# Maxima over pairs of key chunks, and value products issued unit by unit, in the first attention of a two-layer block

**Profiler page.** The page is one execution under the profiler, slowest core; times in us unless marked ns, Lnnn a source line. Parts: engine busy times, 40 slices in busy tenths (PEclk is TensorE's granted clock), DMA queues, the critical chain, the costliest instruction groups (busy, mean ns, idle before and its releaser), DMA issues.

```text
span 403.5 us, 13809 instructions; the slowest of 8 cores (400.0 to 403.5 us)
## 1 busy us (share of the span) xinstructions
PE 379.8 (94%) x5970; PEld 287.4 (71%) x5970; DVE 298.1 (74%) x572; ACT 253.7 (63%) x477; POOL 165.7 (41%) x162
## 2 busy tenths in 40 slices
PE   6879899999989999889999999999999999999996
PEld 5458554555444586557888898888988867788886
DVE  5769786899926577987878878788787868767443
ACT  3653588678598545866767767677676658334442
POOL 2340130049970400339765764656546696000000
PEclk9989999999999999999999999999999999999999
DMA  8966133222000100410223013130131140000000
GB/s 195 191 117 144 56 106 107 80 93 69 4 2 3 42 2 20 127 43 2 106 44 96 21 35 106 42 103 12 38 108 42 47 165 3 2 0 2 2 2 26
DMA packets 14701, 24.25 MB, mean 60 GB/s; under 512 B 1275, under 2 KB 9852, under 8 KB 14628
## 3 DMA queue, kind: packets, MB, share of 16 engines
q1 hardware_dynamic: 14225, 23.09, 20.8%
q10 hardware_dynamic: 416, 0.28, 0.3%
HBM read 17.37 MB, written 0.26 MB: 44 GB/s over the span
## 4 chain that ended last, share of the span: by engine, by line
PE 73%; DVE 13%; ACT 5%; issue 4%; DMA 3%; POOL 0%; SPq 0%; ACTq 0%; DVEq 0%; POOLq 0%
PE bank L1184 57%; PE bank L1403 13%; DVE MX L898 8%; ACT PB L658 3%; DMA U<-W1H 2%; DMA U<-ctx_t 2%; PE bank L1190 1%; PE bank L1431 1%; DVE U L984 1%; DVE WQ L984 1%; ACT ACC L551 1%; PE bank L1568 0%; DVE CTL L840 0%; DVE R L879 0%; ACT R L592 0%
## 5 line engine op out<-in xcount | busy, mean ns | idle before, releaser
L898 DVE TENSOR_REDUCE MX<-bank 128x1 f32<-128x400 f32 (+1 forms) x256 | 133.5, 569 | 45.1 <-PE bank L1184 44.2
L658 ACT ACTIVATE PB<-bank 128x512 f32<-128x512 f32 (+1 forms) x208 | 120.8, 595 | 40.6 <-PE bank L1184 38.1
L530 POOL TENSOR_TENSOR ACC<-ACC,PB 128x512 f32<-128x512 f32 (+1 forms) x77 | 106.5, 1383 | 59.5 <-DVE ACC L969 32.0
L1184 PE MATMUL bank<-U 109*32 109x512 f16 (+2 forms) x920 | 71.9, 359 | 7.9 <-ACT PB L658 2.7
L1184 PEld LDWEIGHTS bank<-U 109*32 109x32 f16 x920 | 26.5, 96 | 36.4 <-ACT PB L658 16.2
L1403 PE MATMUL bank<-PB,U 128*32 128x256 f32 (+2 forms) x520 | 49.3, 380 | 0.2 <-ACT PB L658 0.2
L1403 PE MATMUL bank<-PB,R 128*64 128x256 f32 (+1 forms) x312 | 41.7, 380 | 0.0
L1184 PE MATMUL bank<-QA,R 128*64 128x256 f16 x312 | 39.7, 273 | 0.8 <-ACT PB L658 0.5
L1184 PE MATMUL bank<-QB,R 128*64 128x256 f16 x312 | 39.7, 272 | 0.0
L1184 PE MATMUL bank<-W1H,CTH 128*64 128x128 f16 (+2 forms) x338 | 37.2, 219 | 0.0
L1184 PE MATMUL bank<-W1L,CTH 128*64 128x128 f16 (+2 forms) x338 | 37.1, 219 | 0.0
(11 more groups left out here) (195 smaller groups left out, 762.9 us busy)
## 6 DMA issues: line engine op xcount, KB each, us to landing
S<-w SPq DMA_DIRECT2D x14, 512.0 KB, 4.7
R<-R SPq DMA_DIRECT2D x12, 200.1 KB, 3.1
U<-W1H SPq DMA_DIRECT2D x6, 200.1 KB, 4.8
U<-ctx_t SPq DMA_DIRECT2D x3, 400.0 KB, 8.3
R<-wk SPq DMA_DIRECT2D x2, 512.0 KB, 3.9
R<-wv SPq DMA_DIRECT2D x2, 512.0 KB, 3.2
WQ<-wq SPq DMA_DIRECT2D x2, 512.0 KB, 3.4
WO<-wo SPq DMA_DIRECT2D x2, 512.0 KB, 4.2
```

The lines of the kernel that those rows point to most:

```text
L530: nc.gpsimd.tensor_tensor(out=ACC[0:kr, n % 2, :], in0=ACC[0:kr, n % 2, :], in1=PB[0:kr, s % PR, :], op=ALU.add).then_inc(p_added, 1)
L658: nc.scalar.activation(PB[0:kr, s % PR, :], SBANK[s % 2][0:kr, :], ACT.Exp, scale=L.scale).then_inc(exp_done[l], 1)
L898: nc.vector.tensor_reduce(MX[:, i, qt, ch:ch + 1], MBANK[l][c % len(MBANK[l])][:, 0:w], axis=AX.X, op=ALU.max).then_inc(mx_reduced[l], 1)
L1184: last = mm(o[at:to], lhs[:, at:to], rhs, **flags)
```

**Old kernel.**

- median of three runs: 404.12 us
- the profiled execution's own time; its span on the slowest core: 405.29 us; 403.5 us
- busy over the span: PE, DVE, ACT, POOL: 379.8, 298.1, 253.7, 165.7 us
- 50 to 60 us: PE, DVE, ACT, POOL busy: 9.63, 8.72, 8.27, 3.66 us
- 70 to 80 us: 10.00, 8.60, 7.01, 0.00 us
- 100 to 110 us: 9.56, 9.72, 5.90, 9.34 us
- granted TensorE clock, 0 to 20, 20 to 30, and after 30 us: 1.00, 0.83, 1.00
- GpSimd, a quarter of a weight block (128x256): scaling, subtraction: 463 ns, 694 ns
- loads of the staged weights are issued at: 45.80, 56.62 us (keys), from 61.37 us (values)

**Task.**

```python
q, (k, v) = heads(layernorm(x) @ Wq + bq), heads(split(ctx @ Wkv + bkv))   # 16 heads x 16
scores = einsum('bhqd,bhkd->bhqk', q, k) / sqrt(16) - slope * abs(rel)     # 2048 x 1601 a head
out = softmax(scores, -1) @ v
x = x + tanh(g_xattn[0]) * (out @ Wo + bo)
x = x + tanh(g_ffn[0]) * quantised_linear(layernorm(x))
x = x + tanh(g_xattn[1]) * attention2(layernorm(x), ctx)                    # 16 heads x 64
x = x + tanh(g_ffn[1]) * two_of_eight_experts(layernorm(x))
```

**Change tried.**

- In the first attention a chunk is now two neighbouring groups of keys in two neighbouring banks. VectorE reduces both with one instruction (128 x 2 x 401), and there are 16 chunks to an iteration in place of 32. Two pairs of banks take turns, where four single banks did.
- The list of chunks runs over all units of all iterations, and chunks may be made in the iteration before the one that they were made in till now.
- The value products of unit s-2 are issued at unit s, in every unit. Before, units s-3 and s-2 were issued together in every second unit.
- GpSimd makes the high half of the second attention's weights too, in quarters, and does three of the four blocks ahead of the last two query pairs of the first attention.
- TensorE runs 24 products on nothing at the start (WARM_START), where it ran 13. The banks have new places.

```diff
@@ class Layer
-        self.chunks = heads * NT * NCH
+        self.group = group
+        self.chunks = heads * NT * NCH // group
...
-        starts = [sum(chunks[:u]) for u in range(self.units + 1)]
-        self.plan = [range(a, b) for a, b in zip(starts, starts[1:])]
+        self.plan, done = {}, 0
+        for s, count in enumerate(chunks):
+            last = self.chunks * (self.iters - 1)
+            self.plan[divmod(s, self.units)] = [divmod(c, self.chunks) for c in range(done, min(done + count, last))]
+            done += count
...
@@ Layer.weighed
+        if self.n == 0:
+            return range(s - LAG, s - LAG + 1) if s >= LAG else range(0)
         if u > LAG:
             return range(s - LAG - 1, s - LAG + 1) if u % 2 else range(0)
@@ program
-    L0 = Layer(0, 4, D0 ** -0.5 / KSCALE, [2, 2, 2, 2, 1, 0, 1, 0, 1, 2, 2, 2, 1, 2, 2, 2, 2, 2, 2, 2], 22, 4, 12)
+    maxima = [0, 2, 0, 1, 1, 1, 0, 1, 0, 1, 1, 1, 1, 1, 1, 0, 1, 1, 0, 1, 1, 0, 1, 1, 1, 1]
+    maxima += [1, 0, 1, 1, 0, 1, 0, 0, 1, 0, 1, 0, 0, 0, 0, 1, 1, 1, 1, 1, 1, 0, 1, 1, 1, 0]
+    maxima += [2, 0, 1, 1, 0, 1, 1, 0, 1, 0, 1, 0, 0, 1, 0, 1, 1, 0, 1, 1, 0, 0, 0, 0, 0, 0]
+    L0 = Layer(0, 4, D0 ** -0.5 / KSCALE, maxima, 22, 4, 12, 2)
...
-        BANK = [es.enter_context(nc.psum_tensor(f"bank{i}", [P, 512], F32)) for i in range(8)]
+        BANKS = es.enter_context(nc.psum_tensor("bank", [P, 8, 512], F32))
+        BANK = [BANKS[:, i, :] for i in (0, 1, 2, 4, 5, 6, 3, 7)]
...
-        MBANK = ([BANK[0], BANK[1], BANK[2], BANK[6]], BANK[0:2])
+        MBANK = ([BANKS[:, 2 * i:2 * i + 2, :] for i in range(2)], BANK[0:2])
...
-        WARM_START, WARM_NORM, WARM_HIGH = 13, 21, 3
+        WARM_START, WARM_NORM, WARM_HIGH = 24, 21, 3
@@ GpSimd
+            def split_w1(v, k):
+                pool.wait_ge(w1_loaded[v], 16 * KC)
...
+                for b in range(4):
+                    i = 4 * (2 * v + k) + b
+                    at = slice(256 * b, 256 * b + 256)
+                    nc.gpsimd.tensor_scalar(W1H[:, v, k, at], W1S[:, v, k, at], WSCALE, 0.0, ALU.mult, ALU.add).then_inc(w1_high, 1)
                     pool.wait_ge(w1_high, i + 1)
+                    nc.gpsimd.tensor_scalar(W1S[:, v, k, at], W1S[:, v, k, at], WSCALE, 0.0, ALU.mult, ALU.add).then_inc(w1_scaled, 1)
+                    pool.wait_ge(w1_scaled, i + 1)
+                    nc.gpsimd.tensor_tensor(out=W1L[:, v, k, at], in0=W1S[:, v, k, at], in1=W1H[:, v, k, at],
+                                            op=ALU.subtract).then_inc(w1_low, 1)
+
+            for p in range(2, PAIRS - 2):
+                queries0_rest(p)
+            for v, k in ((0, 0), (0, 1), (1, 0)):
+                split_w1(v, k)
+            for p in range(PAIRS - 2, PAIRS):
+                queries0_rest(p)
+            split_w1(1, 1)
@@ VectorE: chunk_max, and its loop
-                nc.vector.tensor_reduce(MX[:, i, qt, ch:ch + 1], MBANK[l][c % len(MBANK[l])][:, 0:w], axis=AX.X,
+                bank = MBANK[l][c % len(MBANK[l])]
+                scores, axis = (bank[:, :, 0:WMAX + 1], AX.XY) if l == 0 else (bank[:, 0:CHUNKS[part][1]], AX.X)
+                nc.vector.tensor_reduce(MX[:, i, qt, part:part + 1], scores, axis=axis,
                                         op=ALU.max).then_inc(mx_reduced[l], 1)
...
-                        if l == 0 and n == 1 and u >= L.turn_at:
-                            w1_to_high(*divmod(u - L.turn_at, KC))
@@ TensorE: chunk, and its loop
-                    last = tiled(32, o[:, 0:w], QP[0:TERMS, p, at], KP[0:TERMS, p, c0:c0 + w], start=True, stop=ch > 0)
-                    if ch == 0:
-
-                        last = tiled(32, o[:, P * qt:P * qt + P], XTAB[:, qt, j, :], IDP[:, p, :], start=False, stop=True)
+                    for x in range(2):
+
+                        ch = 2 * part + x
+                        c0 = WMAX * ch
+                        last = tiled(32, o[:, x, 0:WMAX + 1], QP[0:TERMS, p, at], KP[0:TERMS, p, c0:c0 + WMAX + 1],
+                                     start=True, stop=ch > 0)
+                        if ch == 0:
+
+                            last = tiled(32, o[:, x, P * qt:P * qt + P], XTAB[:, qt, j, :], IDP[:, p, :], start=False, stop=True)
...
-                        for c in L.plan[u] if n + 1 < L.iters else ():
-                            chunk(l, n + 1, c)
+                        for ahead, c in L.plan.get((n, u), ()):
+                            chunk(l, ahead + 1, c)
```

More of the change, by code:

```diff
@@ L33 @@
 NCH = len(CHUNKS)
+WMAX = (C - 1) // NCH
 WSCALE = 256.0
@@ L52, with __init__ @@
 class Layer:
-    def __init__(self, n, heads, scale, chunks, turn_at, den_at, out_at):
+    def __init__(self, n, heads, scale, chunks, turn_at, den_at, out_at, group):
         self.n = n
@@ L66, in __init__ @@
         self.out_at = out_at
-        starts = [sum(chunks[:u]) for u in range(self.units + 1)]
-        self.plan = [range(a, b) for a, b in zip(starts, starts[1:])]
+        self.plan, done = {}, 0
[3 more added lines that the diff above has]
+            done += count
+        assert done >= last
     def late(self, n):
@@ L95, in program @@
 def program(nc, a, out):
-    L0 = Layer(0, 4, D0 ** -0.5 / KSCALE, [2, 2, 2, 2, 1, 0, 1, 0, 1, 2, 2, 2, 1, 2, 2, 2, 2, 2, 2, 2], 22, 4, 12)
-    L1 = Layer(1, 2, D1 ** -0.5, [2, 2, 1, 1, 1, 1, 1, 2, 2, 2, 1], 11, 3, 8)
+    maxima = [0, 2, 0, 1, 1, 1, 0, 1, 0, 1, 1, 1, 1, 1, 1, 0, 1, 1, 0, 1, 1, 0, 1, 1, 1, 1]
+    maxima += [1, 0, 1, 1, 0, 1, 0, 0, 1, 0, 1, 0, 0, 0, 0, 1, 1, 1, 1, 1, 1, 0, 1, 1, 1, 0]
+    maxima += [2, 0, 1, 1, 0, 1, 1, 0, 1, 0, 1, 0, 0, 1, 0, 1, 1, 0, 1, 1, 0, 0, 0, 0, 0, 0]
+    L0 = Layer(0, 4, D0 ** -0.5 / KSCALE, maxima, 22, 4, 12, 2)
+    L1 = Layer(1, 2, D1 ** -0.5, 7 * [2, 2, 1, 1, 1, 1, 1, 2, 2, 2, 1, 0, 0], 11, 3, 8, 1)
     LS = (L0, L1)
@@ L269, in chunk_of @@
             if l == 0 and n == 0:
[L270 to L274, removed]
+                part, pair, i, qt = c // 8, c // 4 % 2, c // 2 % 2, c % 2
+                return 2 * pair + i, qt, part
+            parts = NCH // LS[l].group
+            return c // (NT * parts), c // parts % NT, c % parts
         def key_head(l, n, i):
@@ L467, in _, with queries0_rest @@
             pool.wait_ge(q0_lo, 2)
-            for p in range(2, PAIRS):
+            def queries0_rest(p):
                 full = ACC[:, p % 2, :]
@@ L474, in _ @@
                 pool.wait_ge(q0_rest, 2 * (p - 2) + 2)
-            for v in range(2):
-                for k in range(KC):
-                    i = 2 * v + k
-                    pool.wait_ge(w1_high, i + 1)
[L480 to L485, removed]
+            def split_w1(v, k):
+                pool.wait_ge(w1_loaded[v], 16 * KC)
+                if (v, k) == (0, 0):
+                    pool.wait_ge(stacked_first, 48)
+                    for n in range(L0.iters):
+                        pool.wait_ge(stacked[n], 48)
+                for b in range(4):
+                    i = 4 * (2 * v + k) + b
+                    at = slice(256 * b, 256 * b + 256)
+                    nc.gpsimd.tensor_scalar(W1H[:, v, k, at], W1S[:, v, k, at], WSCALE, 0.0, ALU.mult, ALU.add).then_inc(w1_high, 1)
+                    pool.wait_ge(w1_high, i + 1)
+                    nc.gpsimd.tensor_scalar(W1S[:, v, k, at], W1S[:, v, k, at], WSCALE, 0.0, ALU.mult, ALU.add).then_inc(w1_scaled, 1)
[9 more added lines that the diff above has]
+            split_w1(1, 1)
             def clear_slot(s):
@@ L853, in queries0_low @@
                 nc.vector.tensor_tensor(QP[rows, p, :], ACC[rows, p % 2, :], QP[rows, p, :], ALU.subtract).then_inc(q0_lo, 1)
[L855 to L862, removed]
             def add_bias0():
@@ L894, in chunk_max @@
                 L = LS[l]
-                i, qt, ch = chunk_of(l, n, c)
-                w = CHUNKS[ch][1]
+                i, qt, part = chunk_of(l, n, c)
                 dve.wait_ge(mx_scored[l], L.chunks * n + c + 1)
-                nc.vector.tensor_reduce(MX[:, i, qt, ch:ch + 1], MBANK[l][c % len(MBANK[l])][:, 0:w], axis=AX.X,
+                if l == 0 and c == 0 and n:
+                    dve.wait_ge(m_neg[l], n)
+                bank = MBANK[l][c % len(MBANK[l])]
+                scores, axis = (bank[:, :, 0:WMAX + 1], AX.XY) if l == 0 else (bank[:, 0:CHUNKS[part][1]], AX.X)
+                nc.vector.tensor_reduce(MX[:, i, qt, part:part + 1], scores, axis=axis,
                                         op=ALU.max).then_inc(mx_reduced[l], 1)
@@ L910, in negate_max @@
                     cols = MS[:, :, :, 0:64:32].rearrange("p j i h -> p h (j i)")
-                    maxima = MX[:, :, :, :].rearrange("p (h j) i c -> p h (j i) c", j=2)
+                    maxima = MX[:, :, :, 0:NCH // 2].rearrange("p (h j) i c -> p h (j i) c", j=2)
                 else:
@@ L1002, in attention @@
                     for u in range(L.units):
-                        for c in L.plan[u] if n + 1 < L.iters else ():
-                            chunk_max(l, n + 1, c)
```

(21 more changed lines are left out.)

**Effect.** Run time stayed within half a per cent, up by 0.32%.

The changed kernel takes 405.83 us against 404.49 us, both medians of 20 runs made side by side; its time is 1.0032 times that of before, with a 95% interval of 1.0022 to 1.0043. It is slower by 0.3%. The forecast was 397 us. In the runs of the experiments cores 0 to 3 had a lower granted clock than the others, with the kernel before too, so what is compared there are stages and spans of cores 4 to 7, at a clock of 0.99 to 1.00 (one run of the kernel before, in which these were slowed too, is left out).

What follows compares the result with a forecast made beforehand. It took TensorE's own stream and VectorE's maxima to hold back the first attention's scores. From 404.1 us it took 7 in the attention and 1 ahead of it, giving 396, and added 1 for stalls: 397 us, range 390.5 to 403.5.

Steps and rivals of the forecast that it cites:

- value products issued unit by unit would cost nothing on TensorE: First attention: lone units' value products were put at no TensorE cost, as products on different bank rows run beside each other.
- a lone unit leaves half of the array to the next scores: TensorE, first attention: a lone unit's value products leave half the array to the next scores, so cost nothing.
- The prediction's own case for a slower kernel: Lone value products don't run beside other work: 52 groups, up to 0.43 us each, 22 us; about 408 us; slower 0.12.
- 13 us less of it: VectorE's load in the first attention falls by about 13 us of its 68, from paired maxima and moved weights.
- in place of 9: VectorE: the 48 pairs of maxima inside the first attention save 9 us, at 0.95 us a pair against 1.13.
- 7 us of gain on the path in the attention: First attention: about half of VectorE's saved 13 us comes back on the path, 7 us; TensorE's full load loses the rest.
- forecast: 2, 1 and 4: First attention: 2 us gained in the first iteration, 1 in the second, 4 in the third, where the chain stood on maxima.
- its reason, the load of VectorE: First attention: VectorE's maxima, with TensorE's own stream, hold scores back; the chain ran through maxima for 6.93 and 5.31 us.
- 1 us to the pairs: Ahead of the first attention: the 16 pairs of maxima there may give 1 us more.
- GpSimd's work would be done in time: GpSimd's additional work ends some us before the queries that it delays are needed.
- the 24 products on nothing bring nothing in time: Kernel start: the longer TensorE start on nothing was put at zero.
- The 1 us for stalls by fewer banks: 1 us added to the forecast for stalls that two pairs of banks bring in place of four single ones.

**Why the prediction was wrong.**

**The main cause.** The prediction said that value products issued unit by unit would cost nothing on TensorE. They cost 5.1 us in the first attention: with the products grouped in twos again and nothing else undone, its four iterations went from 89.7 to 84.6 us. With lone products put alone into the kernel before, they went from 89.0 to 93.3 us. That is more than all that the rest of the change gains, so the kernel came out slower, at 405.83 us against 404.49, where 397 was forecast.

**Why they cost.** A unit's two value products write 64 of the 128 rows of their bank, so they use two of four quarters of TensorE's array, for 0.43 us. Two units of different head pairs, side by side, use four quarters for the same 0.43 us. The prediction read this concurrency rightly, and from it that a lone unit leaves half of the array to the next scores. What it left out is that a unit's scores are four products, one in each quarter, and its exponential needs them all. In the changed kernel's trace two of the scores run beside the lone value products, and the other two start only when those are through, 0.43 us after the value products began. So each unit has this delay, where every second one had it. By the count, 52 more delays of 0.43 us would be 22 us. The 5.1 us are less because the two free quarters don't stand idle, but go on to scores and to products for the maxima; how much of the 22 us comes back in that way wasn't measured by itself. The run that split each lone product in halves over all four quarters tests this: the delay fell to 0.22 us, and the attention from 89.7 to 86.0 us, 3.7 of the 5.1 us. The last 1.4 us stay open; in that run a product is also half as long, and there are twice as many of them. Up to 0.5 us of them may be TensorE's wait for the copy of the output at the start of an iteration, which both kernels with lone products have in the trace and the one with grouped products hasn't.

The Trainium skill (TensorEngine Tiling (Array Packing), Key Properties) says that different tiles of the array can work in parallel. The traces agree for value products of two units (eight instructions in 0.43 us), and for two of the four scores beside a lone unit; they show too that a result spread over all tiles comes no sooner than its busiest tile.

**The other ways to lose.** The boundary of two iterations isn't the main cause: in the first iteration, which has none in front of it, lone products cost 1.2 us, as in the others. With the last two units of each iteration issued together at the next one's start, the attention took 91.2 to 91.5 us, more than with lone products throughout. The prediction's own case for a slower kernel was that lone products don't run beside other work, 22 us of TensorE, for a time of about 408 us. It was the right place; about a quarter of its 22 us came true.

**VectorE's load.** The prediction had 13 us less of it, as it set 0.95 us for the maximum of two banks against 1.13 for two single ones, one behind the other. The maximum of two banks takes 0.987 us by itself, against 0.566 for one. But in a row each starts before the one ahead of it is through. Five single ones in the kernel before:
```profile
70.19 2.50 DVE L898 TENSOR_REDUCE MX<-bank 128x1 f32<-128x401 f32 x5 [0.17 <-PE bank L1184]
```
That is one each 0.48 us, and two of the new ones take 1.90 us, so they start 0.91 us apart. Two single ones thus cost 0.96 or 0.97 us in a row, and the pair saves about 0.05, not 0.18. All maxima in the attention cover 2.3 us less (48.1 to 45.8), in place of 9, and the weights 4.2 less. By the windows of the four iterations VectorE is busy for 67.1 us before and 61.5 after, 5.6 less in all. The Trainium skill (VectorE: DVE Perf Modes, the section on the TRN2 errata) has 120 cycles and, without a faster mode, one more per element at 0.96 GHz for a source in PSUM. By it I estimate 0.96 us for 802 elements and 0.54 for 400; this case's 0.987 and 0.566, for one by itself, lie 3% and 4% above.

**What comes back of it.** The prediction put 7 us of gain on the path in the attention. With lone products taken out, the rest of the change gains 4.4 us there: 0.2 in the first iteration, 1.1 in the second, 3.1 in the third (forecast: 2, 1 and 4), nothing in the fourth. But its reason, the load of VectorE, can't carry all of it. Maxima over half of the keys took 17.8 us off VectorE in the kernel before, three times as much, and gave 2.4 us, nearly all of it in the first and the third iteration. In the third iteration of the change with grouped products TensorE starts 411 products where it started 442 before, and the first iteration takes up 474 in place of 434 in about the same time (22.1 us in place of 22.2): the new plan makes 20, 15 and 13 pairs of maxima in the first three iterations where the equal of 16 each was made, so it moves work to where there was room. That this is the larger part of the gain is argued and not shown: which part of the 4.4 us is the plan's, which is the pairs' and which is that of the weights on GpSimd wasn't run apart.

**Ahead of the attention** the prediction gave 1 us to the pairs. The mean start of the attention went from 43.6 to 43.5 us, so nothing to speak of; that GpSimd's work would be done in time (no engine waits for it in the attention's trace), and that the 24 products on nothing bring nothing in time, held. The 1 us for stalls by fewer banks can't be told from the rest.

**The sum.** In the attention -4.4 and +5.1 us make +0.7, as five cores show; on three cores the third iteration is 0.6 to 0.9 us longer still. On those three, and not on the others, TensorE pauses there in front of a value product for 0.2 to 0.5 us, its weight loads for 0.7 to 0.9, and the profile shows nothing that it waits for; the cause stays open. With the products grouped the third iteration took 19.7 us on all 16 cores profiled. The slowest core of the profiled run lost another 1.6 us behind the attention, where its clock was lowered for 3.4 us; it isn't in the other cores, and isn't an effect that the runs tie to the change.

**What to carry to other kernels.**

Where products fill only part of TensorE's array, issue those that fill the other parts together with them: the cost of a batch is that of its busiest quarter, and what needs all quarters next waits for it. Before spreading work out evenly in time, ask what it does to how evenly it lies on the array.

An engine that ends the chain in some stretches isn't thereby the limit of the stage. Taking 17.8 of 67 us off VectorE gave back 2.4 us here. Nor is an instruction's own duration what it costs in a row: maxima of 0.566 us came every 0.48 us. Test a suspected limit by halving it before counting its whole load as gain.

**What the runs showed of the hardware.**

Products of TensorE that use different quarters don't start in the order of the program. The eight instructions of two units start in two sets of four, 0.22 us apart, and the one that carries the first unit's semaphore increment, the fourth in the program, starts with the second set: so at least one of the second unit's starts before it. Beside a lone unit, two scores start before the value products ahead of them are through.

In the profiled run after, the granted clock of the slowest core fell to half (1.2 GHz) for 3.4 us from 137.8 us on, just behind the first attention, and then rose again. TensorE had been busy for 9.96 of the 10 us up to 134 us and for 2.87 of the 3.8 us after that. On core 5, at the same place of the program, it was busy for 9.96 of 10 and 2.87 of 3.8 us as well, and its clock stayed at 2.4 GHz. The windows of the slowest core:
```profile
130.00:140.00 10.00, 9.07 (x136) 5.36 (x133) 4.28 (x10) 5.51 (x11) 4.59 (x4) 0.89 0.17 43
140.00:150.00 10.00, 10.00 (x168) 9.04 (x166) 6.90 (x20) 3.90 (x8) 0.70 (x1) 0.94 0.01 2
```
The stage from the last exponential of the first attention to the first of the second took 41.6 us on this core and 40.0 to 40.1 on the others. In the kernel before, all eight cores had such a dip of 3.4 to 6.8 us near the start instead, seven of them between 9 and 16 us and the slowest from 24.6 to 28.0, where the changed kernel, with 24 products on nothing at its start, has none. The mean time ahead of the attention was the same, 43.6 and 43.5 us.
